# Attention's first three steps: roots on VectorE by Newton, two steps moved up, idle products, the choice in three parts

## What was changed

The first three steps (`ROOTS_EARLY`) take their roots on VectorE, by a bit-shift guess and three Newton iterations (twelve small operations a step with the offset), and GpSimd issues the gathers of these steps without a root between them. GpSimd keeps the roots from step 3 on, and the numbers of gathers it issues ahead become 0, 0, 0, 5, 6, 8, 8, 8. On VectorE the second half of the rotary, the state products and `phi` of steps 0 and 1 (`STEPS_EARLY`) stand an iteration earlier; the program order of the other engines is kept. TensorE gets 80 idle products ahead of the loop and 12 at each of three places in iterations -1 and 0. The top-two choice is made over steps 0 to 2, 3 to 5 and 6 to 7, after the logits of steps 3, 5 and 7, where it was made over steps 0 to 5 and 6 to 7, after those of 5 and 7.

```diff
@@ -57,7 +57,9 @@
 SYNC_BLANKS = 11
 
 FRONT_UNITS, RANK_UNITS, UNITS = 2, 11, 2 * SEQ_TILES
-ATTENTION_AHEAD = (3, 5, 5, 7, 8, 8, 8, 8)
+STEPS_EARLY = 2
+ROOTS_EARLY = 3
+ATTENTION_AHEAD = (0, 0, 0, 5, 6, 8, 8, 8)
 
 GROUPS = 2 * BATCH + 1
 
@@ -1054,6 +1056,8 @@
         var_pair = [s.sb(f"var_pair{k}", [P, 2, BATCH]) for k in range(2)]
         root_pair = [s.sb(f"root_pair{k}", [P, 2, BATCH]) for k in range(2)]
         offset_pair = [s.sb(f"offset_pair{k}", [P, 2, BATCH]) for k in range(2)]
+        halved, guess = s.sb("halved", [P, 2, BATCH], I32), s.sb("guess", [P, 2, BATCH], I32)
+        newton, root = s.sb("newton", [P, 2, BATCH]), s.sb("root", [P, 2, BATCH])
         rms2 = s.sb("rms2", [P, S, BATCH])
         sum_sq = s.sb("sum_sq", [P, BATCH])
         r1 = [s.sb(f"r1_{k}", [P, BATCH, D]) for k in range(2)]
@@ -1078,7 +1082,7 @@
         same = s.sb("same", [P, BATCH, S, MOE_EXPERTS])
         first_of = s.sb("first_of", [P, BATCH, S])
 
-        choice_parts = (slice(0, S - 2), slice(S - 2, S))
+        choice_parts = (slice(0, 3), slice(3, S - 2), slice(S - 2, S))
         by_step = lambda ap: ap.rearrange("p (b j) e -> p b j e", b=BATCH)
         tops = core.tops[:].rearrange("p k (b j) -> p k b j", b=BATCH)
 
@@ -1124,13 +1128,12 @@
 
                     back.gather_until(pool, 2 * BATCH * (j + 1) + ATTENTION_AHEAD[min(j, len(ATTENTION_AHEAD) - 1)])
 
-
-                    pool.wait_ge(sig["stats_ready"], j + 1)
-                    if j >= 2:
-                        pool.wait_ge(sig["ln_ready"], j - 1)
+                if ROOTS_EARLY <= j < S:
+                    pool.wait_ge(sig["stats_ready"], j + 1 - ROOTS_EARLY)
+                    pool.wait_ge(sig["ln_ready"], j - 1)
                     pool.tensor_tensor(root_pair[j % 2][:].rearrange("p k b -> p (k b)"), var_pair[j % 2][:].rearrange("p k b -> p (k b)"),
                                        half, ALU.pow).then_inc(sig["root_ready"], 1)
-                    pool.wait_ge(sig["root_ready"], j + 1)
+                    pool.wait_ge(sig["root_ready"], j + 1 - ROOTS_EARLY)
                     pool.tensor_tensor(offset_pair[j % 2][:], spread(neg_mean[:], 2, inner=False), root_pair[j % 2][:], ALU.mult).then_inc(sig["rms1_ready"], 1)
 
         @block.scalar
@@ -1250,6 +1253,24 @@
                 nc.vector.tensor_tensor(two(turned_qk), by_head, cos_of(i), ALU.mult)
                 nc.vector.tensor_tensor(two(sin_part), by_head, sin_of(i), ALU.mult).then_inc(sig["qk_read"], 1)
 
+            def rope(i):
+
+                vec.wait_ge(sig["qk_read"], 2 * i + 2)
+                split = lambda x: x[:].rearrange("p t (h s d) -> p (t h) s d", s=2, d=DK // 2)
+                nc.vector.scalar_tensor_tensor(split(turned_qk)[:, :, 0, :], split(turned_qk)[:, :, 0, :], 1.0, split(sin_part)[:, :, 1, :],
+                                               ALU.add, ALU.add)
+                nc.vector.scalar_tensor_tensor(split(turned_qk)[:, :, 1, :], split(turned_qk)[:, :, 1, :], 1.0, split(sin_part)[:, :, 0, :],
+                                               ALU.add, ALU.add).then_inc(sig["rope_ready"], 1)
+
+            def feature_map(i):
+
+                vec.wait_ge(sig["act_done"], i + 1)
+                if i >= 2:
+
+                    vec.wait_ge(sig["kv_done"], 2 * (i - 1))
+                nc.vector.scalar_tensor_tensor(phi[i % 2][:], exp_qk[:], 1.0, turned_qk[:], ALU.min, ALU.max
+                                               ).then_inc(sig["phi_ready"], 1)
+
             def choose(k):
 
                 here = choice_parts[k]
@@ -1284,21 +1305,36 @@
 
                     vec.wait_ge(sig["rms1_ready"], j)
                 nc.vector.tensor_scalar(neg_mean[:], mean_var[:, :, 0], -1.0, None, ALU.mult)
-                nc.vector.tensor_tensor(var_pair[j % 2][:], spread(mean_var[:, :, 1], 2, inner=False),
-                                        core.c("with_eps").rearrange("p (k b) -> p k b", k=2), ALU.add).then_inc(sig["stats_ready"], 1)
+                last = nc.vector.tensor_tensor(var_pair[j % 2][:], spread(mean_var[:, :, 1], 2, inner=False),
+                                               core.c("with_eps").rearrange("p (k b) -> p k b", k=2), ALU.add)
+                if j >= ROOTS_EARLY:
+                    last.then_inc(sig["stats_ready"], 1)
+                else:
+                    link(last)
+
+            def early_roots(j):
+
+                if j >= 2:
+                    vec.wait_ge(sig["ln_ready"], j - 1)
+                v = var_pair[j % 2][:]
+                link(nc.vector.tensor_single_scalar(halved[:], v.bitcast(I32), 1, ALU.arith_shift_right))
+                link(nc.vector.tensor_scalar(guess[:], halved[:], -1.0, RSQRT_GUESS, ALU.mult, ALU.add))
+                y = guess[:].bitcast(F32)
+                for n in range(3):
+                    link(nc.vector.tensor_tensor(newton[:], y, y, ALU.mult))
+                    link(nc.vector.scalar_tensor_tensor(newton[:], newton[:], -0.5, v, ALU.mult, ALU.mult))
+                    into = root_pair[j % 2][:] if n == 2 else root[:]
+                    link(nc.vector.scalar_tensor_tensor(into, newton[:], 1.5, y, ALU.add, ALU.mult))
+                    y = root[:]
+                nc.vector.tensor_tensor(offset_pair[j % 2][:], spread(neg_mean[:], 2, inner=False), root_pair[j % 2][:], ALU.mult
+                                        ).then_inc(sig["rms1_ready"], 1)
 
             link(nc.vector.tensor_single_scalar(core.norm2[:], core.norm2[:], float(np.sqrt(D)), ALU.mult))
             for i in range(first, end):
-                if within(i):
+                if STEPS_EARLY <= i < S:
                     rotary(i, 1)
-                if within(i):
-                    vec.wait_ge(sig["qk_read"], 2 * i + 2)
-                    split = lambda x: x[:].rearrange("p t (h s d) -> p (t h) s d", s=2, d=DK // 2)
-                    nc.vector.scalar_tensor_tensor(split(turned_qk)[:, :, 0, :], split(turned_qk)[:, :, 0, :], 1.0, split(sin_part)[:, :, 1, :],
-                                                   ALU.add, ALU.add)
-                    nc.vector.scalar_tensor_tensor(split(turned_qk)[:, :, 1, :], split(turned_qk)[:, :, 1, :], 1.0, split(sin_part)[:, :, 0, :],
-                                                   ALU.add, ALU.add).then_inc(sig["rope_ready"], 1)
-                if within(i - 1):
+                    rope(i)
+                if max(STEPS_EARLY, 1) <= i <= S:
                     state_after(i - 1, 1)
                 j = i - 2
                 if within(j):
@@ -1325,13 +1361,8 @@
                     nc.vector.tensor_tensor(by_head(heads[:]), by_head(gated[:]),
                                             recip[:].rearrange("p b h -> p (b h)").unsqueeze(2).to_broadcast([P, BATCH * HEADS, DK]), ALU.mult
                                             ).then_inc(sig["heads_ready"], 1)
-                if within(i):
-                    vec.wait_ge(sig["act_done"], i + 1)
-                    if i >= 2:
-
-                        vec.wait_ge(sig["kv_done"], 2 * (i - 1))
-                    nc.vector.scalar_tensor_tensor(phi[i % 2][:], exp_qk[:], 1.0, turned_qk[:], ALU.min, ALU.max
-                                                   ).then_inc(sig["phi_ready"], 1)
+                if STEPS_EARLY <= i < S:
+                    feature_map(i)
                 j = i - 3
                 if within(j):
                     vec.wait_ge(sig["rms2_ready"], j + 1)
@@ -1340,18 +1371,29 @@
                         core.logits[:, j:TILES:S, :], ring.bank("logits", j)[:, 0:BATCH * MOE_EXPERTS].rearrange("p (b e) -> p b e", b=BATCH),
                         spread(rms2[:, j, :], MOE_EXPERTS), ALU.mult)
                     ring.empty(ins, "logits", j)
-                    if j == S - 3:
-                        choose(0)
-                    if j == S - 1:
-                        choose(1)
+                    if j in (3, S - 3, S - 1):
+                        choose((3, S - 3, S - 1).index(j))
                 if within(i + 1):
                     rotary(i + 1, 0)
+                ahead = 0 <= i + 1 < STEPS_EARLY
+                if ahead:
+
+                    if i >= 0:
+                        state_after(i, 0)
+                    rotary(i + 1, 1)
+                    rope(i + 1)
                 if within(i + 3):
                     back.add(nc, vec, core.x[:, :, i + 3, :], i + 3)
-                if within(i):
+                if within(i) and not ahead:
                     state_after(i, 0)
                 if within(i + 3):
                     measure(i + 3)
+                    if i + 3 < ROOTS_EARLY:
+                        early_roots(i + 3)
+                if ahead:
+                    if i >= 0:
+                        state_after(i, 1)
+                    feature_map(i + 1)
 
         @block.tensor
         def _(pe):
@@ -1417,6 +1459,7 @@
```

(5 more changed lines are left out.)

## The computation

```python
def rmsnorm(x, scale):
    return x / jnp.sqrt(jnp.mean(x * x, axis=-1, keepdims=True)) * scale

def phi(x):
    return jax.nn.elu(x) + 1.0

def attention(x, Wq, bq, Wk, bk, Wv, bv, Wg, bg, Wo, bo):
    q = phi(apply_rope(heads(x @ Wq + bq)))
    k = phi(apply_rope(heads(x @ Wk + bk)))
    v = heads(x @ Wv + bv)
    g = heads(jax.nn.sigmoid(x @ Wg + bg))
    ...
    def step(carry, inp):          # a scan over chunks of 64 positions
        S, Z = carry
        qc, kc, vc, gc = inp
        S = S + jnp.einsum('bhtd,bhte->bhde', kc, vc)
        Z = Z + kc.sum(axis=2)
        num = jnp.einsum('bhtd,bhde->bhte', qc, S)
        den = jnp.einsum('bhtd,bhd->bht', qc, Z)[..., None] + 1e-06
        return ((S, Z), gc * (num / den))
    ...
    return out @ Wo + bo

x = x + 0.5 * ffn(layernorm(x))                      # 16 experts, top 2, and a shared one
y = layernorm(x)
a = y + attention(rmsnorm(y, norm1_scale), ...)
m = moe(rmsnorm(a, norm2_scale), router_W, ...)      # 8 experts, top 2 by softmax(x @ router_W)
x = x + (a + m)
x = x + 0.5 * ffn(layernorm(x))
```

## The kernel as it stood

| measure | value |
|---|---|
| time, median of 3 | 724.35 us (720.38 to 727.23) |
| the profiled execution's own time | 723.98 us |
| its span | 722.2 us |
| PE busy | 542.2 us, 75% |
| PEld busy | 411.1 us, 57% |
| POOL busy | 409.4 us, 57% |
| DVE busy | 383.1 us, 53% |
| ACT busy | 298.5 us, 41% |
| gathers of attention (POOL, `attn_back`) | x64, 64.0 us busy, 31.7 us idle before them |
| mean granted TensorE clock | 0.887 |

### One profiled run, no edit

One profiled execution on the slowest core, in us unless ns is written; L12 is line 12 of the kernel. 1 busy time (PEld: TensorE's weight loads), 2 busy tenths in 40 slices (PEclk: granted clock), 3 DMA queues, 4 the chain that ended last, 5 costly groups with the idle time before them and its releaser, 6 DMA issues. The chain is left out here.

```text
span 722.2 us, 11194 instructions
## 1 busy us (share of the span) xinstructions
PE 542.2 (75%) x3019; PEld 411.1 (57%) x3019; DVE 383.1 (53%) x1191; ACT 298.5 (41%) x758; POOL 409.4 (57%) x432
## 2 busy tenths in 40 slices
PE   3989789886054989998579988766667869999800
PEld 3834688874033777777356655545333458888700
DVE  5774434442237799875833333248873325556506
ACT  4745434443024467664013433213554315555400
POOL 5313777772777767110057777635777607777750
PEclk9999999999556699999779999978788999999955
DMA  7260446662111111024411112152111323333229
GB/s 228 75 193 23 110 122 166 164 161 71 44 46 47 40 45 45 15 88 135 87 33 49 52 52 53 44 190 89 52 52 53 97 62 105 102 108 106 80 70 319
DMA packets 69221, 66.28 MB, mean 92 GB/s; under 512 B 14405, under 2 KB 56522, under 8 KB 69162
## 3 DMA queue, kind: packets, MB, share of 16 engines
q1 hardware_dynamic: 56442, 40.99, 19.8%
q0 software_dynamic: 11712, 24.12, 12.0%
q10 hardware_dynamic: 1008, 0.47, 0.2%
HBM read 36.71 MB, written 28.82 MB: 91 GB/s over the span
## 5 line engine op out<-in xcount | busy, mean ns | idle before, releaser
L2044 POOL DMA_INDIRECT ffn_pairs<-ffn_out,ffn_target x79 | 78.7, 996 | 44.2 <-ACT ffn_out L2125 23.3
L866 POOL DMA_INDIRECT ffn_rows<-norm_rows,core_gather_id x79 | 78.0, 988 | 39.2 <-issue 22.9
L314 POOL DMA_INDIRECT attn_back<-ffn_out_rows,core_back_slot x64 | 64.0, 1001 | 31.7 <-issue 18.4
L1770 POOL DMA_INDIRECT expert_rows<-front_norm,front_slot_int x64 | 62.8, 981 | 26.2 <-issue 18.9
L1623 ACT ACTIVATE moe_hid<-moe_hid_ps,core_b 128x320 f32<-128x320 f32 x64 | 33.5, 527 | 52.3 <-PE moe_hid_ps L1601 51.7
L1531 POOL DMA_INDIRECT moe_rows<-moe_rows,core_gather_id x40 | 39.0, 974 | 25.0 <-POOLq L640 13.1
L963 DVE TENSOR_TENSOR ffn_hid<-ffn_gate,ffn_gu_ps 128x256 f32<-128x256 f32 (+1 forms) x40 | 16.7, 418 | 66.4 <-ACT ffn_gate L944 66.2
L1541 POOL DMA_INDIRECT moe_pairs<-moe_out,core_scatter_id x40 | 39.5, 986 | 16.5 <-issue 11.3
L2138 DVE TENSOR_TENSOR ffn_hid<-ffn_gate,ffn_gu_ps 128x256 f32<-128x256 f32 (+1 forms) x40 | 16.7, 417 | 52.5 <-ACT ffn_gate L2116 52.5
L894 PE MATMUL ffn_gu_ps<-core_gate_up,ffn_rows_t 128*128 x158 | 41.7, 387 | 0.0
L2070 PE MATMUL ffn_gu_ps<-core_gate_up,ffn_rows_t 128*128 x158 | 40.9, 381 | 0.0
(11 more groups left out here) (301 smaller groups left out, 1414.2 us busy)
## 6 DMA issues: line engine op xcount, KB each, us to landing
phase_rows<-expert_rows SPq DMA_DIRECT2D x77, 65.0 KB, 1.9
ffn_out_rows<-ffn_out SPq DMA_DIRECT2D x39, 128.0 KB, 2.2
core_moe_w<-in_w SPq DMA_DIRECT2D x8, 512.0 KB
moe_pairs<-core_zero SPq DMA_DIRECT2D x4, 1024.0 KB, 5.5
mixture_pair<-moe_pairs SPq DMA_DIRECT2D x8, 512.0 KB, 4.1
core_x<-in_x SPq DMA_DIRECT2D x8, 256.0 KB, 5.1
norm_rows<-front_norm SPq DMA_DIRECT2D x8, 256.0 KB, 2.4
core_gate_up<-in_gate_up SPq DMA_DIRECT2D x1, 2048.0 KB, 8.6
```

The source lines that it names most:

```text
L314: pool.indirect_dma_start(out=self.got[j % self.depth][:, k, b, :], out_offset=None, in_=self.rows, in_offset=bass.IndirectOffsetOnAxis(ap ...
L866: pool.indirect_dma_start(out=rows[i % ring][:, h, :], out_offset=None, in_=core.norm_rows, in_offset=bass.IndirectOffsetOnAxis(ap=core.ga ...
L1770: pool.indirect_dma_start(out=core.expert_rows, out_offset=bass.IndirectOffsetOnAxis(ap=slot_int[:, j, g:g + 1], axis=0), in_=norm[j % rin ...
L2044: pool.indirect_dma_start(out=core.ffn_pairs, out_offset=bass.IndirectOffsetOnAxis(ap=target[:, n:n + 1], axis=0), in_=out[q % deep][:, h, ...
```

## On the chip

The edit hardly moved the run time (+0.48%).

| | before | after |
|---|---|---|
| time, median of 20 runs | 723.86 us (719.41 to 727.23) | 725.93 us (721.15 to 730.72) |
| ratio to before | | 1.0048, 95% interval 1.0029 to 1.0067 |
| the profiled execution's own time | 723.98 us | 725.92 us |
| mean granted TensorE clock | 0.887 | 0.895 |

The kernel became about 0.5% slower (3.5 us by the ratio, 2.1 us between the two medians), where it was forecast to become 8 us faster.

The account below looks back on a forecast made before the run. Prediction: GpSimd's gathers and roots pace attention's first steps, VectorE limits from 255 us on. Terms 8.3 + 1.5 - 2 give about 8 us faster: 716.5 us, range 710 to 723 us.

Parts of the forecast that it names:

- three roots off GpSimd: Attention's first steps, paced by GpSimd: without three roots and one wait, the 32nd gather moves up about 8.3 us.
- a warmer TensorE and the earlier work on VectorE: Attention's early steps: ScalarE's exponent waits less on VectorE's order, products shorten: 1 or 2 us gained, 1.5 in the sum.
- fewer gathers go ahead later: Step 4 has six gathers ahead instead of eight; step 5's last two stand behind the router's root: about 2 us lost.
- the choice in three parts: Top-two choice in attention: its parts only move work from one slack place to another, worth nothing.
- the limit of all that follows 255 us: From 255 us on VectorE itself is the limit, busy 13.49 of 15 us, with TensorE's clock full.
- Carried to the end: What attention's first steps gain should last to the end of attention; summed gain about 8 us.
- The additions of steps 2 and 3: On VectorE, step 2's additions can start about 6 us earlier and step 3's about 8.
- Twelve Newton operations: Small linked operations on VectorE in each early step: 2.5 to 3 us, mostly in waits it had anyway.
- The forecast's way to the other side: Early steps: Newton chain and idle products delay ScalarE and TensorE, 3 us three times; about 727 us, no separate chance given.

Follow-up runs that it names:

- the second trace of the change: The changed kernel, nothing altered, traced once more in a single run on another chip: attention 171.88 us, the rest 374.65 us.

## Afterwards

### Why the prediction was wrong

The forecast was that three roots off GpSimd let the gathers come 8.3 us earlier, that 1 or 2 us come from a warmer TensorE and the earlier work on VectorE, that 2 us are lost because fewer gathers go ahead later, and that the choice in three parts costs nothing: 8 us faster. Measured: 0.48% slower, about 3.5 us.

- **The main cause: the choice in three parts.** The forecast said that it "move[s] work from one slack place to another: nothing". It costs as much as the whole result: put alone into the kernel before, it made it 0.68% slower (0.39 to 0.96), 4.9 us of 720.58; with the choice put back to two parts, the rest of the change is 0.31% faster than before (0.03 to 0.60, barely clear of nothing). Two things were missed. First, the new part of the choice falls into the iteration from `phi` of step 6 to `phi` of step 7. VectorE has less to do there, but its idle time is four waits of 0.44 to 1.05 us for TensorE, none of them as long as a block of twelve operations, and TensorE is busy for 11.81 of the 12.19 us, so what delays it lengthens the iteration. The forecast took VectorE for the limit of all that follows 255 us. The block, 3.5 us long, moves the next rotary back by 3.4 us, TensorE waits 3.12 us for it and goes on at half its clock, 2.05 us for a product of 1.03, so the iteration takes 16.96 us where it took 12.19. Second, splitting gives little back: an operation over three steps takes 0.26 us where one over six took 0.36, so the later part is 1.2 us shorter (12 operations, 0.29 against 0.39 us from start to start) against 4.8 us paid.

- **The order of the gathers was sized too small: 2 us forecast, about 6 measured.** With eight gathers ahead at steps 3 and 4, and the choice in two parts, the kernel took 0.9889 of the time before; with the five and six that the change has there, and the choice in two parts, it took 0.9969, 5.8 us more. (The kernel before had seven and eight, so a little of the 5.8 us may be the eighth gather at step 3.) The forecast saw the two gathers that go behind the router's root. It did not see that GpSimd, once early, waits 3.69 us for step 3's variances while three gathers of step 4 stand behind the root of step 3, nor what a wait for rows starts. In the first trace of the change VectorE waits 2.57 and 1.08 us for rows, its update of the state comes late, TensorE idles 1.81 and 2.18 us, and soon after each wait products of 1.16 us take up to 2.09. The Trainium skill, on the page "TensorE: Matmul & The Clock Gate", section "HAM oscillation — how this bites in real kernels", describes that a wait for DMA idles TensorE and the next batch of products starts cold. These traces agree in part, at 2.07 against 1.16 us for the output product, but here the wait for DMA is VectorE's, and it does not always end so: in the second trace of the change the first wait (1.70 us of idle TensorE) was followed by products at the full clock and the second (3.48 us) by a clock of 0.54 over 255 to 270 us, where it had been 1.00 before the change.

- **"Carried to the end" held for what got past step 3.** Counted from the first gather, in the first pair of traces, `phi` of step 1 came 13.0 us earlier than before, that of step 3 only 3.2, that of step 6 still 3.2, and that of step 7 1.6 us later. With eight gathers ahead and the choice in two parts it came 12.4 us earlier at step 1, 9.6 at step 3 and 9.6 at step 7. So the change lost its gain at two places, between steps 1 and 3 and between steps 6 and 7.

- **What held.** Counted from the first gather, the 32nd came 8.0 us earlier (8.3 forecast). The additions of steps 2 and 3 came 4.9 and 5.4 us earlier (6 and 8 forecast). Twelve Newton operations took 2.4 to 2.6 us a step in the trace (2.5 to 3 forecast). With the choice in two parts and the eight gathers, the kernel is 1.1% faster than before (0.8 to 1.5), 8.0 us, and attention 9 us shorter in the trace, near the 9.8 us that the forecast gave the roots and the earlier steps together. What each of these two gave was not measured apart.

- **The forecast's way to the other side came near the time by luck.** It had the Newton operations and the idle products eat the gain, at about 727 us; 725.93 was measured. But without the idle products the kernel was no faster (1.0060 of the time before, against 1.0048 with them), and with the Newton operations in place, but the choice in two parts and eight gathers ahead, it was 8.0 us faster than before.

- **The warmer TensorE was worth nothing that shows.** The forecast read a clock of 0.50 until 245 us out of one stretch, 235 to 245 us; in the kernel before it was 0.65, 0.50 and 0.84 in the three stretches of 10 us from 205 us on. Without the idle products attention took 169.72 us, with them 169.68 and 171.88. They raise the clock over 205 to 215 us from 0.53 to 0.83, but with or without them VectorE waits for the rows of steps 4 and 5 (2.41 and 2.40 us without them). The 80 ahead of the loop end at 192.8 us; 4.72 us of idle time later the first transposes of attention take 1.11 us, against 0.66 at the full clock.

- **Open.** Of the 3.5 us, attention accounts for 0.5 in one pair of traces and 3.3 in another; the part behind it was 2.7 and 0.5 us longer. In both traces of the change the start of the last FFN mixture takes about 1.5 to 1.8 us longer (from the last scatter of its rows to its first result's scatter, 23.03 and 22.65 us against 21.19 and 21.17), most of it in the 26 idle products ahead of it, 5.67 and 5.52 us against 4.33 and 4.66. It does not go with the choice: in three parts in the kernel before the same stretch takes 21.11 us, and in the change with the choice in two parts 20.94, but with eight gathers ahead as well 24.44, the longest of all. Nor does it go with the idle products in attention (23.05 without them). Why was not found.

### What to carry to other kernels

A low busy share does not say that a block of work fits: look for one gap that is as long as the block, and in a chain of two engines that wait for each other count the block in full, and on top the slower clock at which a TensorE that was left idle may go on. When an engine that issues transfers in program order gets faster, look again at what stands behind its next wait: numbers tuned for the old order put transfers behind that wait that could have gone ahead of it. Change such an order and an unrelated split in separate steps, since here one hid what another gained.

### What the runs showed of the hardware

The price of VectorE's small operations is mostly fixed. Groups by line, operations of the choice, before over six steps and after over three (busy us, mean ns, idle):

```profile
L288 DVE TENSOR_TENSOR attn_same<-core_logits,core_tops 128x192 f32<-128x192 f32 x2 | 0.7, 358 | 0.1
```

```profile
L290 DVE TENSOR_TENSOR attn_same<-core_logits,core_tops 128x96 f32<-128x96 f32 x4 | 1.0, 257 | 0.1
```

Half the elements take 72% of the time, and the Newton operations on 8 elements that multiply two tensors take 166 ns. The Trainium skill, on the page "VectorE: DVE Perf Modes", section "The TRN2 errata — SBUF-src ops pay a fixed extra latency per instruction", gives (N+151)/0.96 ns for an fp32 `tensor_tensor` addition and says that it holds at 512 and 2048 elements. These traces agree for other `tensor_tensor` operations at 8, 96 and 192 elements (166, 257 and 358 ns): the formula gives 166, 257 and 357 ns.

Not expected was how readily TensorE's clock falls in this pipeline: in the first trace of the change TensorE waited 3.12 us, in the middle of iterations with the clock at 1.00 (300 to 307 us), and the next product ran at 1.2 GHz instead of 2.4, 2.05 us instead of 1.03, at a granted clock of 0.50 from 313.30 to 315.14 us. In other traces the fall came at another place: in the second trace of the change the product behind a wait of 3.11 us took 1.18 us and the next one, of 1.03 us at the full clock, 1.91.
